# A norm's scaling moved to VectorE, TensorE's last loop written out, and the first tile's start reordered, in a conditioned transformer of two blocks

## The chip, the core and the metric

The kernel runs on one core of a Trainium2 chip. The metric is the device time of one launch in microseconds (us). TensorE multiplies matrices into the PSUM banks, VectorE and ScalarE work elementwise, GpSimd too but on SBUF alone, and SyncE's queue issues all transfers between HBM and SBUF.

## What is computed

Eight sequences of 512 positions with 512 features pass through two blocks, both steered by a condition vector of 128 numbers per sequence. Cut to what matters:

```python
def ada_rmsnorm(x, t, gamma_w, beta_w):                      # block 0, twice
    return (t @ gamma_w.T) * x * rsqrt(mean(x * x) + EPS) + (t @ beta_w.T)
x = x + (t @ attn_alpha_w.T) * attention(ada_rmsnorm(x), W_q, W_k, W_v, W_o)     # 16 heads of 32
x = x + (t @ ffn_alpha_w.T) * ((silu(h @ gate_w.T) * (h @ hidden_w.T)) @ out_w.T + out_b)
# block 1
h = x * ((t @ norm_w.T + 1.0) * rsqrt(mean(x * x) + EPS))    # a gain, no bias
val, gate = split(h @ up_w.T)
hid = val * gelu(gate)                                       # 2048 features
y = act_quant(hid) @ weight_quant(down_w).T                  # 8 bits per position, three levels
x = y + x
```

## The kernel before, in words

A tile is one sequence, held as 4 blocks of 128 features by 512 positions; B = 8 tiles, KT = 4 blocks, JT = 16 blocks of the 2048 hidden features. Three stages run one after the other, each over all eight tiles: A (attention), B (the gated product of block 0), C (block 1). Each engine has its own program, and semaphores join them. A full-precision product is done as three reduced ones: each operand is split into a high part (a Copy to the reduced type, ScalarE, `norm_hi`, `split_up_hi`) and a low part (the difference, `norm_lo`, `split_up_lo`), and 12 matmuls of 128x128 by 128x512 make one output bank.

**The norm of the next tile** (`pool_norm`, L653) is made while the present tile is computed. GpSimd squares and adds the 4 blocks (L240, L248); TensorE sums over partitions (`norm_sum`, L254); VectorE makes four small steps (`norm_start`, L261 to L268) that end in a first guess of the reciprocal root; GpSimd refines it by three Newton rounds of four tiny operations (`norm_newton`, L278 to L284); TensorE spreads the result over the partitions (`norm_rows`, L224), ScalarE copies it to `ss` (`norm_copy`, L293), GpSimd multiplies the four blocks by it (`norm_mul`, L297), ScalarE applies gain and bias (`norm_mod`, L301), then the high and the low part follow (L306, L310). In stage C the bias is a zero.

**Stage C.** For each tile `pe_C` runs 16 steps. A step is `gate_up` and `value_up`, 12 matmuls each (L716). `gate_up` of a step waits for both parts of its weights (`s_uh`, `s_ul`). The up weights stay in SBUF and are split anew for every tile, two steps ahead, into two buffers: ScalarE's L706, then VectorE's L710. After the gate product ScalarE takes the Gelu (L733), VectorE multiplies (L969), ScalarE takes the absolute value (L944), VectorE keeps the maximum (L978). Beside it the tile before is quantised (L982, L989) and multiplied by the three-level weights in four bursts of 16 matmuls (`down_burst`, L881). `norm_sum` stands ahead of step 8 and `norm_rows` ahead of step 10; `norm_copy` follows step 10 on ScalarE, and `norm_mod` and `norm_hi` follow steps 11 to 14 there, ahead of the next `split_up_hi`. A tile begins with `h_ready`, the wait for all high and low parts, and after the maximum of the tile before (L897). TensorE's program for tiles 1 to 6 is a loop of three passes, whose body holds two tiles (L1227); tile 0, tile 7 and the closing work are written out. ScalarE's and VectorE's programs of this stage are written out already. The norm's time in GpSimd's program ends with `norm_lo`; SyncE loads the next x into `xn` after it (L1114).

**The first tile** has a start of its own. SyncE issues x[0] as one transfer of 1 MB (L1150), then W_q, the condition, all seven modulation matrices (1.8 MB, L1153), the output bias, W_k, W_v, W_o. ScalarE squares the four blocks, VectorE adds them (L248); squares 1 to 3 share one buffer, so each waits for the addition before. TensorE runs `norm_sum`, 8 of the 28 modulation products (L1187; each is two records in the trace), `norm_rows`, then `project_first(0)` (Q and K of the first group, L1201), the other 20 modulation products, V (L365), `project_first(1)`. GpSimd does the Newton rounds. VectorE splits W_q (L1286) after `norm_start`, copies the modulations, multiplies four blocks (L297), splits W_k, and only then makes the four low parts (L310).

Of the kernel before, what the change touches and what calls it, by code (L numbers as in the profile page):

```python
# [37 lines left out]
MODS = 7  # L38
# [25 lines left out]
def build(nc, x, wA, wB, wC, wD, modw, cond, outb, out):  # L64
# [5 lines left out]
    with ctx:  # L70
# [76 lines left out]
        s_modld = sem("s_modld")  # L147
        s_raw = [sem(f"s_raw{i}") for i in range(4)]
# [84 lines left out]
        def square(eng, T, kt, pool=False):  # L233
            to = sq if kt else ss
            if kt == 0:
                eng.wait_ge(s_xn, 16 * (T + 1))
            if kt >= 2:
                eng.wait_ge(s_ss, 3 * T + kt - 1)
            if pool:
                eng.tensor_tensor(to[:, :], xn[:, kt], xn[:, kt], ALU.mult).then_inc(s_sq, 1)  # L240
            else:
                eng.activation(to[:, :], xn[:, kt], ACT.Square).then_inc(s_sq, 1)

        def add_squares(eng, T, i):
            eng.wait_ge(s_sq, 4 * T + i + 2)
            if i:
                eng.wait_ge(s_ss, 3 * T + i)
            eng.tensor_tensor(ss[:, :], ss[:, :], sq[:, :], ALU.add).then_inc(s_ss, 1)  # L248
# [404 lines left out]
        def pool_norm(pool, T, par):  # L653

            for kt in range(KT):
                square(pool, T, kt, pool=True)
# [274 lines left out]
        def act_C(act_, t, par, prev=True, cur=True, norm=True):  # L931
            T, s = 2 * B + t, JT * (B + t)

            def step(j, p, j0=False, end=False):
                if not cur:
                    return
                if not end:
                    split_up_hi(act_, s + j + 1, j + 1, 1 - p, rawC, s_wC)
                elif norm:
                    split_up_hi(act_, s + j + 1, 0, 1 - p, rawC, s_wC)  # L940
                at_least(act_, s_am, JT * t + j - (0 if j0 else 1))
                activate(act_, s + j, p, j0, ACT.Gelu)
                act_.wait_ge(s_mul, s + j + 1)
                act_.activation(act[:, p], block(j, par), ACT.Abs).then_inc(s_abs, 1)  # L944

            step(0, 0, j0=True)
            step(1, 1)
            for j in range(2, JT):
                step(j, j % 2, end=(j == JT - 1))
                if prev and j == KT + 2:  # L950
                    act_.wait_ge(s_bf, t)
                    act_.wait_ge(s_xo, KT * (B + t - 1))
                    act_.activation(fac[:, :], bank[N_BANK][:, :], ACT.Copy).then_inc(s_fc, 1)
                if norm and j == C_NORM + 2:
# [173 lines left out]
        def _(pool):  # L1128
# [7 lines left out]
            norm_newton(pool, 0)  # L1136
# [5 lines left out]
            pool_norm(pool, 2 * B + 1, 1)  # L1142
            with pool.Fori(0, B // 2 - 1) as i:
                for par in (0, 1):
                    pool.wait_ge(s_xo, KT * (2 * i + (B + par)))
                    pool_norm(pool, 2 * i + (2 * B + 2 + par), par)
# [34 lines left out]
        def _(pe):  # L1181
# [3 lines left out]
            def modulations(first, last):  # L1185
                for m in range(first, last):
                    mm = pe.matmul(bank[PV_BANK][:, B * m:B * m + B],  # L1187
# [4 lines left out]
            def project_first(g):  # L1192
                for which in range(2):
                    pe.wait_ge(s_wh, which + 1)
                    pe.wait_ge(s_wl, which + 1)
                    to, done = bank_free(pe, JOBS_FIRST, 0, "QK"[which] + str(g))
                    for k in range(12):
                        kt, (a, c) = k // 3, THREE[k % 3]
                        if k % 3 == 0:
                            pe.wait_ge(s_lo, kt + 1)  # L1200
                        mm = pe.matmul(to[:, :], wq[:, a, which, kt, 128 * g:128 * g + 128],  # L1201
                                       h[:, 0, c, kt], start=(k == 0), stop=(k == 11))
                    mm.then_inc(done, 1)
# [10 lines left out]
            project_first(1)  # L1214
# [19 lines left out]
        def _(act_):  # L1234
            square(act_, 0, 0)
            square(act_, 0, 1)
            square(act_, 0, 2)
            square(act_, 0, 3)
# [39 lines left out]
        def _(dve):  # L1278
            for i in range(3):
                add_squares(dve, 0, i)  # L1280
# [8 lines left out]
            weights_lo(0)  # L1289
            src = bank[PV_BANK][:, 0:MODS * KT * B].rearrange("p (m b) -> p m b", b=B)  # L1290
            to = mods[:, :, 0:MODS * KT].rearrange("p b m -> p m b")
            dve.wait_ge(s_mod, 1)
            dve.tensor_copy(to[:, 0:A_A * KT], src[:, 0:A_A * KT]).then_inc(s_modv, 1)
# [8 lines left out]
            dve.wait_ge(s_mod, 2)  # L1302
# [63 lines left out]
```

## Time and profile before

| | before |
|---|---|
| runs | 2832.78, 2833.40, 2834.79 us; median 2833.4 |
| the profiled execution | 2833.47 us, span 2831.7 us |
| TensorE busy | 2777.1 us, 98% |
| weight loads (overlap the matmuls) | 2206.2 us, 78% |
| VectorE, ScalarE, GpSimd busy | 1630.2, 1392.1, 535.7 us |
| stage A, B, C begin near | 60, 912, 1971 us |

The span is the time on the engines; the profiled execution's own time has 1.8 us more around it. Busy shares are averages over stages. A matmul's record is a little longer than its share of a packed row, since records overlap.

### The profile page before, as it was taken

What the parts mean: (1) busy time and instruction counts of PE and PEld (TensorE: products, weight loads), DVE (VectorE), ACT (ScalarE), POOL (GpSimd) and SP (SyncE); (2) the same over time, 40 slices, a digit from 0 to 9 for tenths busy, and PEclk for the clock granted to TensorE, in tenths of its full rate; (3) what the DMA queues carried; (4) which work ended last, traced back from release to release, by engine and by line L of the source; (5) the groups of instructions that cost most, each with busy time, mean ns of one, the idle gap of its engine ahead of it and who ended that gap; (6) DMA issues with size and microseconds to landing.
All of it is one profiled execution on the core that took longest, in us unless ns stands there. A gap on an engine that the chain in (4) does not pass through costs nothing. (4 is left out here: it accounts for less than half of the span.)

```text
span 2831.7 us, 42197 instructions
## 1 busy us (share of the span) xinstructions
PE 2777.1 (98%) x14906; PEld 2206.2 (78%) x14906; DVE 1630.2 (58%) x2447; ACT 1392.1 (49%) x2624; POOL 535.7 (19%) x642
## 2 busy tenths in 40 slices
PE   7999999999999999999999999999999999999998
PEld 6777777777776888888888888888877777777775
DVE  4866866866757443434344434444766666666666
ACT  4866866866867343434343343434434334334331
POOL 2211211211211030302021111203121321321300
PEclk9999999999999999999999999999999999999999
DMA  5323323333334310101010101031100010010001
GB/s 173 85 76 99 97 76 83 104 85 83 92 86 153 111 53 0 52 0 52 0 52 0 52 0 52 15 132 61 49 34 16 30 45 16 30 45 16 30 30 45
DMA packets 51778, 163.48 MB, mean 58 GB/s; under 512 B 8608, under 2 KB 8608, under 8 KB 41888
## 3 DMA queue, kind: packets, MB, share of 16 engines
q1 hardware_dynamic: 51616, 161.26, 18.5%
q8 instruction: 109, 1.79, 0.3%
q14 instruction: 53, 0.43, 0.0%
HBM read 85.73 MB, written 25.17 MB: 39 GB/s over the span
## 5 line engine op out<-in xcount | busy, mean ns | idle before, releaser
L716 PE MATMUL bank<-h,up 128*128 128x512 f32 x6144 | 1434.1, 391 | 10.1 <-issue 10.1
L716 PEld LDWEIGHTS bank<-h,up 128*128 128x128 f32 x6144 | 1149.8, 188 | 253.8 <-issue 14.4
L421 ACT ACTIVATE P<-bank,negmax 128x512 f32<-128x512 f32 x512 | 352.7, 691 | 108.3 <-DVE negmax L410 102.3
L410 DVE TENSOR_REDUCE negmax<-bank 128x1 f32<-128x512 f32 x512 | 341.0, 681 | 83.3 <-PE bank L405 83.3
L733 ACT ACTIVATE act<-bank 128x512 f32<-128x512 f32 x256 | 152.7, 597 | 480.3 <-PE bank L716 342.3
L742 PE MATMUL bank<-hidden,dn 128*128 128x512 f32 x1536 | 367.9, 389 | 0.0
L772 DVE TENSOR_TENSOR prod<-bank,act 128x512 f32<-128x512 f32 x128 | 88.5, 692 | 472.9 <-PE bank L716 472.9
L742 PEld LDWEIGHTS bank<-hidden,dn 128*128 128x128 f32 x1536 | 288.1, 188 | 60.3 <-issue 0.4
L428 PE MATMUL bank<-ident,P 128*128 128x128 f32 x2048 | 309.7, 274 | 10.7 <-ACT ss L293 5.7
L428 PEld LDWEIGHTS bank<-ident,P 128*128 128x128 f32 x2048 | 249.7, 141 | 80.8 <-issue 14.1
L944 ACT ACTIVATE act<-hid 128x512 f32<-128x512 f32 x128 | 80.9, 632 | 365.6 <-DVE hid L969 365.6
L350 PE MATMUL bank<-h,wq 128*128 128x512 f32 x720 | 249.6, 431 | 0.0
L278 POOL TENSOR_TENSOR nrm<-nrm 128x4 f32<-128x4 f32 x72 | 22.6, 314 | 1195.5 <-DVE nrm L268 1191.8
L710 DVE TENSOR_TENSOR up<-rawB,up 128x1024 fp32r<-128x1024 f32 x128 | 167.6, 1310 | 101.9 <-ACT up L706 101.9
L764 ACT ACTIVATE hidden<-prod 128x512 fp32r<-128x512 f32 x128 | 80.7, 631 | 286.2 <-DVE prod L772 286.2
L405 PE MATMUL bank<-QK 96*128 96x512 f32 x512 | 217.1, 425 | 0.9 <-ACT P L421 0.9
L710 DVE TENSOR_TENSOR up<-rawC,up 128x1024 fp32r<-128x1024 f32 x128 | 176.6, 1379 | 58.9 <-ACT up L706 58.9
L969 DVE TENSOR_TENSOR hid<-bank,act 128x512 f32<-128x512 f32 x128 | 88.4, 691 | 200.3 <-PE bank L716 157.1
L310 POOL TENSOR_TENSOR h<-xn,h 128x512 fp32r<-128x512 f32 x92 | 121.4, 1320 | 350.1 <-ACT h L306 348.8
L442 DVE COPY PT<-bank 128x512 f32<-128x512 f32 x256 | 174.3, 681 | 7.7 <-PE bank L428 7.1
L440 ACT ACTIVATE PT<-bank 128x512 f32<-128x512 f32 x256 | 153.4, 599 | 50.1 <-PE bank L428 45.3
L297 POOL TENSOR_TENSOR xn<-xn,ss 128x512 f32<-128x512 f32 x92 | 134.2, 1490 | 230.9 <-ACT ss L293 230.9
(107 smaller groups left out, 2775.1 us busy)
## 6 DMA issues: line engine op xcount, KB each, us to landing
QK<-stage SPq DMA_DIRECT2D x384, 128.0 KB, 2.4
xn<-x SPq DMA_DIRECT2D x24, 1024.0 KB, 4.9
xr<-x SPq DMA_DIRECT2D x24, 1024.0 KB, 4.8
x<-xr SPq DMA_DIRECT2D x16, 1024.0 KB, 3.9
rawB<-wB SPq DMA_DIRECT2D x16, 768.0 KB, 5.9
rawC<-wC SPq DMA_DIRECT2D x16, 512.0 KB, 3.4
out<-xr SPq DMA_DIRECT2D x7, 1024.0 KB, 4.3
rawD<-wD SPq DMA_DIRECT2D x8, 512.0 KB, 5.8
```

The costliest lines, as they stand in the source:

```text
L297: dve.tensor_tensor(xn[:, kt], xn[:, kt], ss[:, :], ALU.mult).then_inc(s_xm, 1)
L350: mm = pe.matmul(bank[PJ_BANK[i]][:, :], wq[:, a, which, kt, 128 * FEATS[g]:128 * FEATS[g] + 128], h[:, 0, c, kt], start=(k == 0), stop=(k ...
L405: pe.matmul(bank[S_BANK[n % 3]][:, :], QK[:, g % 2, 0, hh, 128 * qt:128 * qt + 128], QK[:, g % 2, 1, hh], start=True, stop=True).then_inc( ...
L410: dve.reduce_max(negmax[:, n:n + 1], bank[S_BANK[n % 3]][:, :], AX.X, negate=True).then_inc(s_nm, 1)
L421: act_.activation(P[:, n % 4], bank[S_BANK[n % 3]][:, :], ACT.Exp, bias=negmax[:, n:n + 1], accum_out=sums[:, n // UN % 2, c:c + 1]).then_ ...
L428: mm = pe.transpose(bank[T_BANK[n % 2]][:, 128 * kt:128 * kt + 128], P[:, n % 4, 128 * kt:128 * kt + 128], ident[:, :])
L440: eng.activation(to, src, ACT.Copy).then_inc(s_evA, 1)
L442: eng.tensor_copy(to, src).then_inc(s_evV, 1)
L710: dve.tensor_tensor(up[:, p, 1], raw[:, j, 0:2 * D], up[:, p, 0], ALU.subtract).then_inc(s_ul, 1)
L716: mm = pe.matmul(bank[to][:, :], up[:, p, a, D * half + 128 * kt:D * half + 128 * kt + 128], h[:, par, c, kt], start=(k == 0), stop=(k == 11))
L733: act_.activation(act[:, p], bank[G_BANK][:, :], func).then_inc(s_act, 1)
L742: mm = pe.matmul(bank[Y_BANK[m]][:, :], dn[:, p, a, 128 * m:128 * m + 128], hidden[:, p, c], start=(first and k == 0), stop=(last and k == 2))
```

## The change

For tile 0 x comes in four transfers, one per block, each with a semaphore; ScalarE squares blocks 0 and 2, VectorE squares 1 and 3 and adds, each into a buffer of its own. The Newton rounds of tile 0 run on VectorE. The first two modulation matrices have a transfer of their own, ahead of W_q; the other five follow W_k. VectorE splits W_q after the first modulations' copy and W_k after the four low parts. TensorE takes 8 more modulation products ahead of Q, and the last 12 between Q and K. In stage C the four multiplications by the norm leave GpSimd and the four applications of the gain leave ScalarE: one VectorE instruction per block does both, in steps 11 to 14, and ScalarE's high part of a block stands in the step after, between the Gelu and the absolute value. TensorE's loop over tiles 1 to 6 is written out.

```diff
+        def piece_loaded(eng, kt):
+            eng.wait_ge(s_x0[kt] if kt < KT - 1 else s_xn, 16)
+        def first_squares_even(act_):
+            for kt, to in ((0, ss), (2, Rx)):
+                piece_loaded(act_, kt)
+                act_.activation(to[:, :], xn[:, kt], ACT.Square).then_inc(s_sq0, 1)
+        def first_squares_odd(dve):
+            piece_loaded(dve, 1)
+            dve.tensor_tensor(sq[:, :], xn[:, 1], xn[:, 1], ALU.mult).then_inc(s_sq, 2)
...
+            dve.tensor_tensor(ss[:, :], ss[:, :], sq[:, :], ALU.add).then_inc(s_ss, 1)
+            piece_loaded(dve, 3)
+            dve.tensor_tensor(Of[:, :], xn[:, 3], xn[:, 3], ALU.mult).then_inc(s_sq, 2)
...
+            dve.tensor_tensor(ss[:, :], ss[:, :], Rx[:, :], ALU.add).then_inc(s_ss, 1)
...
+            dve.tensor_tensor(ss[:, :], ss[:, :], Of[:, :], ALU.add).then_inc(s_ss, 1)
+        def norm_scale(dve, T, b, gamma, kt):
+            dve.wait_ge(s_nr, T + 1)
+            dve.scalar_tensor_tensor(out=xn[:, kt], in0=xn[:, kt], scalar=mod(b, gamma, kt), in1=ss[:, :],
+                                     op0=ALU.mult, op1=ALU.mult).then_inc(s_xh, 1)
@@ pool_norm(pool, T, par, scale=True)
             for kt in range(KT):
-                norm_mul(pool, T, kt)
+                if scale:
+                    norm_mul(pool, T, kt)
@@ act_C, step(j)
                 activate(act_, s + j, p, j0, ACT.Gelu)
+                if norm and C_NORM + 4 <= j < C_NORM + 4 + KT:
+                    norm_hi(act_, T + 1, 1 - par, j - C_NORM - 4)
                 act_.wait_ge(s_mul, s + j + 1)
                 act_.activation(act[:, p], block(j, par), ACT.Abs).then_inc(s_abs, 1)
@@ act_C, after step(j)
-                if norm and C_NORM + 3 <= j < C_NORM + 3 + KT:
-                    norm_mod(act_, T + 1, t + 1, C_G, ZERO, j - C_NORM - 3)
-                    norm_hi(act_, T + 1, 1 - par, j - C_NORM - 3)
@@ dve_C, step(j)
                 maximum(j, p)
+                if norm and C_NORM + 3 <= j < C_NORM + 3 + KT:
+                    norm_scale(dve, T + 1, t + 1, C_G, j - C_NORM - 3)
@@ gpsimd: norm_newton(pool, 0) removed; scale=False for T > 2 * B
@@ sync
-            sp.dma_start(flat(xn), x[0]).then_inc(s_xn, 16)
+            for kt in range(KT):
+                sp.dma_start(xn[:, kt], x[0][:, L * kt:L * kt + L]
+                             ).then_inc(s_x0[kt] if kt < KT - 1 else s_xn, 16)
+            sp.dma_start(condT[:, :], cond).then_inc(s_mod0, 16)
+            sp.dma_start(modraw[:, 0:A_A], modw[:, 0:A_A]).then_inc(s_mod0, 16)
             sp.dma_start(raw_qk[:, 0], wA[0]).then_inc(s_raw[0], 16)
-            sp.dma_start(condT[:, :], cond).then_inc(s_modld, 16)
-            sp.dma_start(modraw[:, :, :], modw).then_inc(s_modld, 16)
+            sp.dma_start(raw_qk[:, 1], wA[1]).then_inc(s_raw[1], 16)
+            sp.dma_start(modraw[:, A_A:MODS], modw[:, A_A:MODS]).then_inc(s_modld, 16)
             sp.dma_start(bo[:, :], outb).then_inc(s_modld, 16)
-            sp.dma_start(raw_qk[:, 1], wA[1]).then_inc(s_raw[1], 16)
@@ tensor (modulations from A_A * KT on go to T_BANK[0]; project_first(g) does one of Q, K)
-            pe.wait_ge(s_modld, 48)
+            pe.wait_ge(s_mod0, 32)
             modulations(0, A_A * KT)
             norm_rows(pe, 0, T_BANK[1])
-            project_first(0)
-            modulations(A_A * KT, MODS * KT)
+            pe.wait_ge(s_modld, 32)
+            modulations(A_A * KT, F_B * KT)
+            project_first(0, 0)
+            modulations(F_B * KT, MODS * KT)
+            project_first(0, 1)
...
-            with pe.Fori(0, B // 2 - 1) as i:
-                for par in (1, 0):
-                    pe_C(pe, 2 * i + (2 - par), par)
-            pe_C(pe, B - 1, 1, norm=False)
+            for t in range(1, B):
+                pe_C(pe, t, t % 2, norm=(t < B - 1))
@@ scalar: four squares replaced by first_squares_even; vector: add_squares by first_squares_odd
             norm_start(dve, 0, T_BANK[1])
-            weights_lo(0)
+            norm_newton(dve, 0)
...
             dve.tensor_copy(to[:, 0:A_A * KT], src0[:, 0:A_A * KT]).then_inc(s_modv, 1)
+            weights_lo(0)
             for kt in range(KT):
                 norm_mul(dve, 0, kt)
-            weights_lo(1)
             for kt in range(KT):
                 norm_lo(dve, 0, 0, kt)
+            weights_lo(1)
             weights_lo(2)
```

## Rows read from the trace of the kernel before

**Rows 1.** The page's busy times: engine, us (share of the span), instructions.

```profile
PE 2777.1 (98%) x14906; PEld 2206.2 (78%) x14906; DVE 1630.2 (58%) x2447; ACT 1392.1 (49%) x2624; POOL 535.7 (19%) x642
```

**Rows 2.** Who waited for whom, TensorE: us in total, times, longest.

```profile
PE bank L716 <- issue: 10.1, 9, 2.8
```

**Rows 3.** Timeline, TensorE, stage C: start, us, what, count [idle before].

```profile
2045.47 19.50 PE L716 MATMUL bank<-h,up 128*128 128x512 f32 x84 [1.46 <-issue]
...
2143.74 5.69 PE L716 MATMUL bank<-h,up 128*128 128x512 f32 x24 [0.52 <-issue]
...
2166.93 3.10 PE L716 MATMUL bank<-h,up 128*128 128x512 f32 x12
...
2274.66 4.37 PE L716 MATMUL bank<-h,up 128*128 128x512 f32 x12 [2.82 <-issue]
...
2488.29 2.98 PE L716 MATMUL bank<-h,up 128*128 128x512 f32 x12 [2.69 <-issue]
...
2592.71 3.10 PE L716 MATMUL bank<-h,up 128*128 128x512 f32 x12
...
2697.28 3.10 PE L716 MATMUL bank<-h,up 128*128 128x512 f32 x12
```

**Rows 4.** Timeline, all engines, tile 1, steps 9 to 12.

```profile
2123.06 0.69 DVE L969 TENSOR_TENSOR hid<-bank,act 128x512 f32<-128x512 f32 x1 [1.87 <-PE bank L716]
...
2125.40 1.23 DVE L710 TENSOR_TENSOR up<-rawC,up 128x1024 fp32r<-128x1024 f32 x1
...
2134.36 6.50 POOL L297 TENSOR_TENSOR xn<-xn,ss 128x512 f32<-128x512 f32 x4 [16.00 <-ACT ss L293]
...
2141.59 2.05 DVE L710 TENSOR_TENSOR up<-rawC,up 128x1024 fp32r<-128x1024 f32 x1 [0.18 <-ACT up L706]
```

**Rows 5.** Timeline, all engines, GpSimd, tile 0's last low part of the norm.

```profile
2059.51 1.29 POOL L310 TENSOR_TENSOR h<-xn,h 128x512 fp32r<-128x512 f32 x1 [4.15 <-ACT h L306]
```

**Rows 6.** Instruction transfers, 2062 to 2166 us (tile 1), then 2268 to 2276: packets, MB, share.

```profile
q8 instruction: 4, 0.07, 0.3%
...
q8 instruction: 2, 0.03, 1.8%
```

**Rows 7.** Timeline, all engines, the first 60 us.

```profile
5.84 0.63 ACT L242 ACTIVATE ss<-xn 128x512 f32<-128x512 f32 x1 [3.82 <-DMA xn<-x]
...
9.79 0.69 DVE L248 TENSOR_TENSOR ss<-ss,sq 128x512 f32<-128x512 f32 x1 [0.69 <-ACT sq L242]
...
12.51 0.16 DVE L261 TENSOR_SCALAR nrm<-bank 128x4 f32<-128x4 f32 x1 [2.02 <-PE bank L254]
...
12.89 3.58 PE L1187 MATMUL bank<-condT,modraw 128*128 128x8 f32 x16 [0.42 <-DMA bo<-outb]
12.91 0.17 DVE L266 TENSOR_SCALAR nrm<-nrm 128x4 int32<-128x4 int32 x1
...
18.50 1.12 PE L224 MATMUL bank<-ident,nrm 128*128 128x128 f32 x4 [2.03 <-POOL nrm L284]
...
20.35 2.50 DVE L297 TENSOR_TENSOR xn<-xn,ss 128x512 f32<-128x512 f32 x4 [3.57 <-ACT ss L293]
...
22.77 2.28 DVE L1286 TENSOR_TENSOR wq<-raw_qk,wq 128x2048 fp32r<-128x2048 f32 x1
...
25.80 7.69 PE L1201 MATMUL bank<-h,wq 128*128 128x512 f32 x24 [6.18 <-DVE h L310]
26.02 0.63 ACT L306 ACTIVATE h<-xn 128x512 fp32r<-128x512 f32 x1
...
33.32 5.36 PE L1187 MATMUL bank<-condT,modraw 128*128 128x8 f32 x40
...
51.91 5.60 PE L1201 MATMUL bank<-h,wq 128*128 128x512 f32 x24
```

**Rows 8.** Stretches: TensorE busy (records), granted clock, DMA share, GB/s.

```profile
37.00:38.00 1.00, 1.00 (x6) 0.50 0.95 221
```

**Rows 9.** Timeline, SyncE's queue, stage C.

```profile
2588.53 0.33 SPq L1115 DMA_DIRECT2D xn<-x  x1
```

More of the change, by code:

```diff
@@ L147, in build @@
         s_modld = sem("s_modld")
+        s_mod0 = sem("s_mod0")
+        s_x0 = [sem(f"s_x0{i}") for i in range(KT - 1)]
+        s_sq0 = sem("s_sq0")
         s_raw = [sem(f"s_raw{i}") for i in range(4)]
@@ L230, in mod, with square, add_squares @@
             return mods[:, b, which * KT + kt:which * KT + kt + 1]
-        def square(eng, T, kt, pool=False):
+        def square(pool, T, kt):
             to = sq if kt else ss
             if kt == 0:
-                eng.wait_ge(s_xn, 16 * (T + 1))
+                pool.wait_ge(s_xn, 16 * (T + 1))
             if kt >= 2:
[L238 to L245, printed above, removed]
-            if i:
-                eng.wait_ge(s_ss, 3 * T + i)
-            eng.tensor_tensor(ss[:, :], ss[:, :], sq[:, :], ALU.add).then_inc(s_ss, 1)
+                pool.wait_ge(s_ss, 3 * T + kt - 1)
+            pool.tensor_tensor(to[:, :], xn[:, kt], xn[:, kt], ALU.mult).then_inc(s_sq, 1)
+        def add_squares(pool, T, i):
+            pool.wait_ge(s_sq, 4 * T + i + 2)
+            if i:
+                pool.wait_ge(s_ss, 3 * T + i)
+            pool.tensor_tensor(ss[:, :], ss[:, :], sq[:, :], ALU.add).then_inc(s_ss, 1)
+        def piece_loaded(eng, kt):
[7 more added lines that the diff above has]
+            dve.tensor_tensor(sq[:, :], xn[:, 1], xn[:, 1], ALU.mult).then_inc(s_sq, 2)
+            dve.wait_ge(s_sq0, 1)
+            dve.wait_ge(s_sq, 2)
+            dve.tensor_tensor(ss[:, :], ss[:, :], sq[:, :], ALU.add).then_inc(s_ss, 1)
+            piece_loaded(dve, 3)
+            dve.tensor_tensor(Of[:, :], xn[:, 3], xn[:, 3], ALU.mult).then_inc(s_sq, 2)
+            dve.wait_ge(s_sq0, 2)
+            dve.wait_ge(s_ss, 1)
+            dve.tensor_tensor(ss[:, :], ss[:, :], Rx[:, :], ALU.add).then_inc(s_ss, 1)
+            dve.wait_ge(s_sq, 4)
+            dve.wait_ge(s_ss, 2)
+            dve.tensor_tensor(ss[:, :], ss[:, :], Of[:, :], ALU.add).then_inc(s_ss, 1)
         def norm_sum(pe, T, at):
@@ L651, in dve_A, with pool_norm @@
                     neg_max(dve, b + 1, m - 1)
-        def pool_norm(pool, T, par):
+        def pool_norm(pool, T, par, scale=True):
             for kt in range(KT):
-                square(pool, T, kt, pool=True)
+                square(pool, T, kt)
                 if kt > 0:
@@ L1135, in _ @@
                                base=0, pattern=[[-1, 128]], channel_multiplier=1).then_inc(s_const, 1)
-            norm_newton(pool, 0)
             with pool.Fori(1, B + 1) as T:
@@ L1141, in _ @@
                     pool_norm(pool, 2 * i + (B + 2 - par), par)
-            pool_norm(pool, 2 * B + 1, 1)
+            pool_norm(pool, 2 * B + 1, 1, scale=False)
             with pool.Fori(0, B // 2 - 1) as i:
@@ L1145, in _ @@
                     pool.wait_ge(s_xo, KT * (2 * i + (B + par)))
-                    pool_norm(pool, 2 * i + (2 * B + 2 + par), par)
+                    pool_norm(pool, 2 * i + (2 * B + 2 + par), par, scale=False)
         @block_.sync
         def _(sp):
-            sp.dma_start(flat(xn), x[0]).then_inc(s_xn, 16)
+            for kt in range(KT):
[3 more added lines that the diff above has]
+            sp.dma_start(modraw[:, 0:A_A], modw[:, 0:A_A]).then_inc(s_mod0, 16)
             sp.dma_start(raw_qk[:, 0], wA[0]).then_inc(s_raw[0], 16)
-            sp.dma_start(condT[:, :], cond).then_inc(s_modld, 16)
-            sp.dma_start(modraw[:, :, :], modw).then_inc(s_modld, 16)
+            sp.dma_start(raw_qk[:, 1], wA[1]).then_inc(s_raw[1], 16)
+            sp.dma_start(modraw[:, A_A:MODS], modw[:, A_A:MODS]).then_inc(s_modld, 16)
             sp.dma_start(bo[:, :], outb).then_inc(s_modld, 16)
-            sp.dma_start(raw_qk[:, 1], wA[1]).then_inc(s_raw[1], 16)
             sp.dma_start(raw_vo[:, 0], wA[2]).then_inc(s_raw[2], 16)
@@ L1186, in modulations @@
                 for m in range(first, last):
-                    mm = pe.matmul(bank[PV_BANK][:, B * m:B * m + B],
+                    mm = pe.matmul(bank[PV_BANK if m < A_A * KT else T_BANK[0]][:, B * m:B * m + B],
                                    modraw[:, m // KT, 128 * (m % KT):128 * (m % KT) + 128], condT[:, :],
@@ L1190, in modulations, with project_first @@
                 mm.then_inc(s_mod, 1)
[L1192 to L1203, printed above, removed]
-            pe.wait_ge(s_modld, 48)
+            def project_first(g, which):
+                pe.wait_ge(s_wh, which + 1)
+                pe.wait_ge(s_wl, which + 1)
+                to, done = bank_free(pe, JOBS_FIRST, 0, "QK"[which] + str(g))
+                for k in range(12):
+                    kt, (a, c) = k // 3, THREE[k % 3]
+                    if k % 3 == 0:
+                        pe.wait_ge(s_lo, kt + 1)
+                    mm = pe.matmul(to[:, :], wq[:, a, which, kt, 128 * g:128 * g + 128],
+                                   h[:, 0, c, kt], start=(k == 0), stop=(k == 11))
+                mm.then_inc(done, 1)
+            pe.wait_ge(s_mod0, 32)
             modulations(0, A_A * KT)
             norm_rows(pe, 0, T_BANK[1])
-            project_first(0)
-            modulations(A_A * KT, MODS * KT)
+            pe.wait_ge(s_modld, 32)
[3 more added lines that the diff above has]
+            project_first(0, 1)
             pe.wait_ge(s_wh, 3)
@@ L1213, in _ @@
                 project_v(pe, JOBS_FIRST, 0, tt)
-            project_first(1)
+            project_first(1, 0)
+            project_first(1, 1)
             for n in range(3):
@@ L1234, in _ @@
         def _(act_):
[L1235 to L1238, printed above, removed]
+            first_squares_even(act_)
             def weights_hi(w):
@@ L1278, in _ @@
         def _(dve):
-            for i in range(3):
-                add_squares(dve, 0, i)
+            first_squares_odd(dve)
             def weights_lo(w):
@@ L1288, in _ @@
             norm_start(dve, 0, T_BANK[1])
-            weights_lo(0)
-            src = bank[PV_BANK][:, 0:MODS * KT * B].rearrange("p (m b) -> p m b", b=B)
+            norm_newton(dve, 0)
+            src0, src = (bank[i][:, 0:MODS * KT * B].rearrange("p (m b) -> p m b", b=B) for i in (PV_BANK, T_BANK[0]))
             to = mods[:, :, 0:MODS * KT].rearrange("p b m -> p m b")
             dve.wait_ge(s_mod, 1)
-            dve.tensor_copy(to[:, 0:A_A * KT], src[:, 0:A_A * KT]).then_inc(s_modv, 1)
+            dve.tensor_copy(to[:, 0:A_A * KT], src0[:, 0:A_A * KT]).then_inc(s_modv, 1)
+            weights_lo(0)
             for kt in range(KT):
                 norm_mul(dve, 0, kt)
-            weights_lo(1)
             for kt in range(KT):
                 norm_lo(dve, 0, 0, kt)
+            weights_lo(1)
             weights_lo(2)
@@ L1301, in _ @@
                 stage_lo(dve, JOBS_FIRST, 0, 0, which, which + 1)
-            dve.wait_ge(s_mod, 2)
+            dve.wait_ge(s_mod, 3)
             dve.tensor_copy(to[:, A_A * KT:C_G * KT], src[:, A_A * KT:C_G * KT]).then_inc(s_modv, 1)
```

## The prediction

> **What bounds the kernel now.** I read the page's busy times first: TensorE is busy for 2777.1 of 2831.7 us, and no other engine is above 58% [rows 1]. So what can be won without taking matmuls away lies in the 54.6 us of TensorE's idleness, and in matmuls that run at its lower clock. The sum below is made against the profiled execution's own 2833.47 us, which is 0.1 us from the median of the runs, 2833.4.
>
> Next, who TensorE waits for. Of L716, the up products, the view says "issue", 9 times, 10.1 us, the longest 2.8 [rows 2]. The timeline tells what they are [rows 3]. Seven stand ahead of step 13 of a tile with a following one: 1.46 us in tile 0, and 0.52 in tile 1, a pattern that comes back unchanged in tiles 2 to 6. The other two, 2.82 and 2.69 us, stand at 2271.8 and 2485.6, between tiles 2 and 3 and tiles 4 and 5: there, and nowhere else, TensorE's loop jumps back. 1.46 + 6 x 0.52 + 2.82 + 2.69 = 10.09, so all nine are placed.
>
> Third, the timeline of the first 60 us: TensorE's real work begins at 25.80 [rows 7], behind one chain through all engines.
>
> **Stage C, the jump back.** The loop's two passes back cost more than the idle time: the first 12 matmuls after the first take 4.37 us where 2.98 and 3.10 stand elsewhere [rows 3]. From the start of tile 2 to that of tile 6 is 2592.71 - 2166.93 = 425.78 us for four tiles, with two jumps; a tile with none behind it takes 2697.28 - 2592.71 = 104.57. 425.78 - 4 x 104.57 = **7.5 us** for both jumps. Written out, tiles 2 to 6 follow one another as tile 6 and 7 do now, across the end of the loop, without a gap [rows 3]. The price is code: five written-out transitions must be fetched in time. Tile 1, straight code of one loop pass, brings 4 instruction transfers of 16 KB in 104 us and has no gap from them; at the jump two fall within 8 us [rows 6]. Nothing new that is waited for in straight code shows, so I take the whole 7.5; bounds 0 and 7.5.
>
> The Trainium skill (Runtime: NRT & Kernel Launch, Instruction fetch mechanics) says that a taken branch whose target has left the small instruction buffer stalls until it is fetched, and that straight code is fetched ahead. By that rule the term is the same; stage A's loop should then pay as well, and the view has no such wait for any other line of TensorE than L716 [rows 2]. So the rule alone doesn't give the size, and the row decides.
>
> **Stage C, step 13.** What is late is the low part of the up weights (L710). In an undisturbed step VectorE runs from the product at 2123.06 to the end of L710 at 2126.63, 3.57 us of a step's 5.45 [rows 4] (24 matmuls, 0.227 each: the last of [rows 7] has 5.60 for 24, of which 0.16 is the last record's overhang). In step 11 GpSimd runs its four multiplications, 2134.36 to 2140.86, and L710 ends at 2143.64, having taken 2.05 instead of 1.23; TensorE resumes at 2143.74 [rows 3, 4]. The change takes the 6.5 us off GpSimd. In place of them VectorE gets one instruction a step in steps 11 to 14, four per tile in seven tiles. The trace has no such instruction in stage C; the nearest are two-input ones of 128x512, 0.69 us [rows 4], up to 1.63 if slowed like the 6.50 us' four on GpSimd. With 0.69 the step's chain is 4.26 us, 1.2 under the 5.45. ScalarE loses a pass over the block per step ahead of the weights' high part, and its high part (0.63 [rows 7]) moves to the time in which it waited for the product. So 1.46 + 6 x 0.52 = **4.6 us** go. Cover gone: at 1.9 us for the new instruction the wait is back.
>
> The Trainium skill (SBUF — State Buffer, SBUF: two separate sides) has a rule against this move: a VectorE operation with two SBUF inputs and a GpSimd one that reads SBUF exclude each other for a whole instruction. L710 and L297 above lengthen each other, as it says. By it the new instruction could wait for one low part (1.29 [rows 5]) each time; that is the third rival.
>
> Late next: the last high part now follows step 15's Gelu. From the end of the gate product: Gelu and high part, 0.63 each (the size of [rows 7]), low part 1.29 [rows 5], 2.6 with a handover, against the value product's 12 x 0.227 = 2.73. In tiles 1 to 6 a burst of 16 matmuls comes after that and covers it; tile 0 has none. I take 0.1 us lost once, bounds 0 and 0.6. GpSimd's squares and SyncE's load of xn start about 1 us later, with some 40 us to spare before the norm's sum. Stage C: 7.5 + 4.6 - 0.1 = **12.0 us**.
>
> **The first tile, step by step** (all from [rows 7] unless said).
> - x: all of it is there at 5.8, where ScalarE begins. In four pieces the first come earlier; the last can't be before the same bytes have moved, so 5.8 again (bounds 5.3, 6.5). Behind it VectorE has a square and two additions of 0.69 and handovers, 2.1: the sum stands at 7.9, before it stood at 10.48.
> - norm_sum took 12.51 - 10.48 = 2.0, so 9.9; VectorE's first four small steps 0.65, to 10.6. The 12 Newton operations at 0.2 each (12.51 to 12.91 is two dependent steps) give 13.0; GpSimd ended at 18.5.
> - TensorE must first do its 8 modulations, 3.6 us, from 9.9 to 13.5; the spreading, 1.1, ends at 14.6, before 19.6.
> - VectorE meanwhile copies the modulations and splits W_q: 2.28 from 13.8, until 16.1. ScalarE has the norm's copy by 15.3. So the multiplications begin at 16.1, before 20.35: 4.3 won.
> - They take 2.5, to 18.6, and the low parts follow at once, since W_k's split (2.28, between them before) is behind them: the first at 19.3, Q begins at 19.4, before 25.80. The last high part ended 6.3 after the first multiplication (26.65 - 20.35), so 22.4, its low part 23.1.
> - Q's last three matmuls end at 23.8, or 24.4 at the lower clock. Before, Q and K took 25.80 to 33.32; K's 12 at 0.227 are 2.7, so Q took 4.8, that is 0.4 a matmul: TensorE ran at its lower clock of 1.2 GHz after the idle time, and rose at its end.
> - The 8 modulations ahead of Q wait for their matrices: before, all seven were there at 12.9, and the 2.9 MB of W_q and them had taken 5.84 to 12.9; now W_k's 1 MB is ahead of the last five, so 15.3. They fill 15.3 to 18.9, in time. W_k's split ends at 25.4 and is waited for by nobody if 12 modulations stand between Q and K.
> - 12 modulations, 24 records: 0.13 each as in the block of 40 gives 3.2; at the higher clock alone 2.3, at the lower 4.8. The block of 40 was followed by a granted clock of 0.5 [rows 8], and V, 13.5 us from 38.4 to 51.91, took 48 x 0.227 = 10.9 plus 2.6 for it.
> - So best: 23.8 + 2.3 + K 2.7 + V 10.9 + second group 5.5 = 45.2; worst: 24.4 + 4.8 + K 5.1 + 10.9 + 5.5 = 50.7. Before: 51.91 + 5.60 = 57.5. Gain 12.3 or 6.8. The block of 12 is short against the 3.7 us or so that the block of 40 ran before the clock fell, which speaks for the better half; but Q, paced by the low parts, may not have raised it. I take 47.2: **10.3 us**.
>
> The stacking transfers of Q and K are issued behind K's evacuation as before, and the loads keep their order otherwise; GpSimd's squares for tile 1 start some 4 us earlier, off the path.
>
> Sum: 2833.47 - 12.0 - 10.3 = **2811.2 us**.
>
> **The rivals.**
> 1. The lower clock stays through Q, the 12 modulations and K: gain at the start 6.8, so 2814.7. For it: Q began at that clock for 4.8 us, and TensorE idles between its early pieces still. Against: eight more products fill the idle time. 0.17.
> 2. The gap at the jump isn't the jump's: something that both pairs meet (a transfer of xn is issued late in each tile) holds TensorE, and stays. Then 2811.2 + 7.5 = 2818.7. Against: the same load is issued at 2588.53, 4.2 us ahead of tile 6's begin, where no gap is [rows 3, 9]. 0.05.
> 3. VectorE becomes what steps 13 to 16 wait for: the new instruction waits for GpSimd's low part, 0.69 + 1.29 = 1.98, chain 5.55 against 5.45 and handovers, 0.1 to 0.3 us in 28 steps: up to 8 us back, 2811.2 + 3 to 8, about 2815. Against: the low part now falls after the Gelu, when VectorE is past it. 0.08.
> 4. Slower: the written-out program is not fetched in time. Some 4 instruction transfers per tile [rows 6], six tiles, 24 places where straight code would stop for the 2.8 us of a jump: 67 us, so 2811.2 + 7.5 + 67, near 2880 at worst; it decides from 8 such stops (8 x 2.8 = 22.4) on. Against: tiles 0 and 7 are straight code now, and tile 1 has none. 0.04.
>
> **How the numbers follow.** The forecast as summed has 0.64, rivals 1 to 4 0.17, 0.05, 0.08 and 0.04; 0.02 is left for a start that wins nothing (2821). The range reaches from 2807.5 (best clock, x 0.5 earlier) to 2818 (rival 1 with some of rival 3). A measurement of this kernel can tell 0.2%, 5.7 us, from no change: faster by more than that 0.93, within it 0.03, slower 0.04.
>
> **What would show it.** Right: no "issue" wait on L716 at tile boundaries or ahead of step 13; L710 near 1.23 in step 11; tiles 2 to 7 starting 104.0 us apart; Q beginning near 19.4; the last projection of the start ending between 45 and 51; a new VectorE line of 0.69 us, 28 times. Wrong: a wait of TensorE in steps 12 to 16 released by VectorE, a new gap at an instruction transfer, a start whose Newton rounds or pieces of x take longer than 2.4 and 5.8, or a gap at tile 1's begin above 0.6.

## The result, and the profile after

The changed kernel took 2812.2 us (median of 4 runs, 2810.95 to 2812.66) against 2833.1 for the kernel before (median of 4): a ratio of 0.9925 with a 95% interval of 0.9907 to 0.9942. The forecast was 2811.2. The profiled execution took 2811.8 us, span 2810.0, so 21.7 us less of span than before.

First the page's busy times and TensorE's waits in the changed kernel, the views of [rows 1, 2]. L716 is L745 now, the burst's L881 is L910, and L1219 are the modulation products; the numbers shift by a few lines from run to run.

```profile
PE 2772.4 (99%) x14906; PEld 2206.4 (79%) x14906; DVE 1625.6 (58%) x2489; ACT 1371.0 (49%) x2594; POOL 485.1 (17%) x602
```

```profile
PE bank L1219 <- DMA bo<-outb: 2.3, 1, 2.3
...
PE bank L745 <- issue: 0.7, 1, 0.7
```

Of the nine "issue" waits, 10.1 us, one of 0.7 is left. Stage C on TensorE's timeline (start, us, what, count, [idle before]) stands against [rows 3]:

```profile
1963.33 2.88 PE L745 MATMUL bank<-h,up 128*128 128x512 f32 x12
...
2052.87 3.00 PE L745 MATMUL bank<-h,up 128*128 128x512 f32 x12 [0.68 <-issue]
...
2156.79 3.10 PE L745 MATMUL bank<-h,up 128*128 128x512 f32 x12
...
2260.58 3.10 PE L745 MATMUL bank<-h,up 128*128 128x512 f32 x12
...
2571.98 3.10 PE L745 MATMUL bank<-h,up 128*128 128x512 f32 x12
...
2772.76 5.82 PE L745 MATMUL bank<-h,up 128*128 128x512 f32 x24
```

Tiles 2 to 5 take 2571.98 - 2156.79 = 415.19 us where they took 425.78, and each is 103.8 us, the 104.57 of before less 0.77. From the stage's first matmul (1963.33; 1971.46 before) to the last up products (2772.76; 2794.22 before) stage C won 13.3 us.

The start, TensorE's timeline, against [rows 7]:

```profile
9.44 1.83 PE L277 MATMUL bank<-ones,ss 128*128 128x1 f32 x8 [9.44 <-DVE ss L271]
11.14 3.56 PE L1219 MATMUL bank<-condT,modraw 128*128 128x8 f32 x16
14.55 1.09 PE L227 MATMUL bank<-ident,nrm 128*128 128x128 f32 x4
17.97 3.58 PE L1219 MATMUL bank<-condT,modraw 128*128 128x8 f32 x16 [2.33 <-DMA bo<-outb]
21.40 4.61 PE L1232 MATMUL bank<-h,wq 128*128 128x512 f32 x12
25.85 2.89 PE L1219 MATMUL bank<-condT,modraw 128*128 128x8 f32 x24
28.59 4.45 PE L1232 MATMUL bank<-h,wq 128*128 128x512 f32 x12
32.88 11.04 PE L393 MATMUL bank<-wq,h 128*128 128x512 f32 x48
43.76 5.60 PE L1232 MATMUL bank<-h,wq 128*128 128x512 f32 x24
```

L1232 are the projections: Q from 21.40, K from 28.59, the second group from 43.76, with V (L393) between. The last projection ends at 49.36, before at 57.51: 8.15 us won. K takes 4.3 us where 2.7 is its time at the higher clock, and the table of stretches has a granted clock of 0.57 there, and 1.00 in Q's stretch above it (stretch, length, then busy time and records of TensorE's matmuls, its weight loads, VectorE, ScalarE and GpSimd; then clock, DMA share, GB/s):

```profile
22.00:24.00 2.00, 2.00 (x6) 1.61 (x5) 1.29 (x2) 1.97 (x4) 0.00 (x0) 1.00 0.00 0
...
28.00:30.00 2.00, 2.00 (x9) 1.73 (x9) 1.10 (x2) 0.00 (x0) 0.87 (x1) 0.57 0.18 74
30.00:32.00 2.00, 2.00 (x7) 1.56 (x6) 0.00 (x0) 0.00 (x0) 1.92 (x3) 0.57 0.04 8
```

8.15 + 13.3, and 0.2 in the closing work, are the 21.7 us. So both sums of the prediction were near: 12.0 for stage C, 10.3 for the start. Whether their terms were right is another matter, and the experiments are about that.

### The profile page after: what moved, and what is told of

It reads as the page before. It is cut to its first block, busy times and chain, and to the rows that moved or that the text cites. A ratio compares the mean times of both kernels' runs of the same rounds, so it can differ in the third digit from the quotient of the medians.

```text
span 2810.0 us, 41969 instructions
## 1 busy us (share of the span) xinstructions
PE 2772.4 (99%) x14906; PEld 2206.4 (79%) x14906; DVE 1625.6 (58%) x2489; ACT 1371.0 (49%) x2594; POOL 485.1 (17%) x602
## 4 chain that ended last, share of the span: by engine, by line
PE 95%; ACT 2%; DVE 1%; issue 1%; DMA 0%; SPq 0%; ACTq 0%; DVEq 0%
PE bank L745 50%; PE bank L771 12%; PE bank L456 7%; PE bank L378 5%; PE bank L487 4%; PE bank L910 4%; PE bank L433 4%; PE bank L393 3%; PE bank L537 3%; ACT P L449 1%; PE bank L277 1%; PE bank L497 1%; PE bank L1232 1%; PE bank L227 0%; DMA bo<-outb 0%
## 5 line engine op out<-in xcount | busy, mean ns | idle before, releaser
L745 PE MATMUL bank<-h,up 128*128 128x512 f32 x6144 | 1431.4, 391 | 0.7 <-issue 0.7
L745 PEld LDWEIGHTS bank<-h,up 128*128 128x128 f32 x6144 | 1149.9, 188 | 241.0 <-issue 1.4
L739 DVE TENSOR_TENSOR up<-rawC,up 128x1024 fp32r<-128x1024 f32 x128 | 162.3, 1268 | 30.1 <-ACT up L735 30.1
L735 ACT ACTIVATE up<-rawB 128x1024 fp32r<-128x1024 f32 (+1 forms) x128 | 134.1, 1048 | 13.3 <-PE bank L745 13.3
```

The costliest lines, as they stand in the source:

```text
L735: act_.activation(up[:, p, 0], raw[:, j, 0:2 * D], ACT.Copy).then_inc(s_uh, 1)
L739: dve.tensor_tensor(up[:, p, 1], raw[:, j, 0:2 * D], up[:, p, 0], ALU.subtract).then_inc(s_ul, 1)
L745: mm = pe.matmul(bank[to][:, :], up[:, p, a, D * half + 128 * kt:D * half + 128 * kt + 128], h[:, par, c, kt], start=(k == 0), stop=(k == 11))
```

## The experiments

**The three parts alone.** Each is the kernel before with one part of the change, edits as in the diff above.

```diff
start_only:   all of the first tile's edits; TensorE's loop and the norm's scaling as before
scale_only:   norm_scale, scale=False and the moved norm_hi; the rest as before
unroll_only:
-            with pe.Fori(0, B // 2 - 1) as i:
-                for par in (1, 0):
-                    pe_C(pe, 2 * i + (2 - par), par)
-            pe_C(pe, B - 1, 1, norm=False)
+            for t in range(1, B):
+                pe_C(pe, t, t % 2, norm=(t < B - 1))
```

> The kernel before with the first tile's start alone changed. Theory (three independent gains: start 8.2, TensorE's loop 7.5, step 13 with its tiles' ends 5.9 us): 2833.1 - 8.2 = 2824.9, the last projection of the start ends at 49.4 us, and stage C shows its nine issue waits, 10.1 us. Rival (the gains are joined: the stalls of stage C depend on when the tiles' transfers fall): the start gains 8 but the waits in stage C change by more than 1 us in sum.

> The kernel before with the norm's scaling on VectorE alone (loop and start as before). Theory: the waits ahead of step 13 go, 0.78 us in each of tiles 1 to 6 (0.52 idle and 0.26 of refilling) and 1.2 net in tile 0, together 5.9: 2833.1 - 5.9 = 2827.2, with both waits at the jump left, 2.8 and 2.7. Rival (VectorE is then what the step waits for): a gain under 3 us, waits of TensorE in steps 12 to 16.

> The kernel before with TensorE's loop written out alone. Theory (the jump costs it): 2833.1 - 7.5 = 2825.6, no wait at the starts of tiles 3 and 5, seven waits ahead of step 13 left, 4.6 us. Rival (what stops TensorE there is the transfer of xn that is in flight at each tile's end, or the pair of tiles, not the jump): no gain, the two waits stay. Rival (code that is fetched too late): slower than before.

Measured (kernel before beside them: 2833.45): start_only 2825.1, ratio 0.9971 (0.9960 to 0.9982); scale_only 2820.4, 0.9954 (0.9940 to 0.9967); unroll_only 2825.5, 0.9974 (0.9964 to 0.9984). The first and the third are as expected. The second won 13.0 us where 5.9 were expected, and 5.9 and the 7.5 of the jumps make 13.4. The three gains are 8.4 + 13.0 + 8.0 = 29.4 us, the whole change 20.9: some 8 us are won by two parts, each alone. scale_only has TensorE's loop, and yet no wait at its first jump, which stands ahead of tile 3, nor at its second:

```profile
2265.61 3.40 PE L887 MATMUL bank<-q,wdq 128*128 128x512 bf16 x15
2269.07 3.01 PE L722 MATMUL bank<-h,up 128*128 128x512 f32 x12
2271.92 0.60 PE L903 MATMUL bank<-ident,mx 128*128 128x128 f32 x4
```

In unroll_only the seven waits ahead of step 13 stand alone, as expected:

```profile
PE bank L716 <- issue: 4.5, 7, 1.5
```

**What the jump waits for.** In the kernel before, SyncE issues the load of the next xn, 1 MB, 0.9 us before the tile's last burst of TensorE, and the code behind the jump is fetched at 2271 to 2272, when the burst has nearly ended. Timeline of TensorE and SyncE's queue, and the one instruction transfer of that microsecond (packets, MB, share of 16 engines), kernel before:

```profile
2267.31 0.33 SPq L1115 DMA_DIRECT2D xn<-x  x1
...
2268.22 3.63 PE L881 MATMUL bank<-q,wdq 128*128 128x512 bf16 x16
```

```profile
q8 instruction: 1, 0.02, 6.0%
```

late_load takes the data out of the way and leaves the loop.

```diff
             if following is not None:
                 sp.wait_ge(s_lo, 4 * (T + 2))
+                sp.wait_ge(s_G, JT * (B + t + 1) + 3)
                 sp.dma_start(flat(xn), following).then_inc(s_xn, 16)
```

> The kernel before; in stage C SyncE loads the next xn only after step 2 of the next tile, so no transfer of x is in flight at the jump. If the jump itself costs the time: same as before, 2833, waits of 2.8 and 2.7 at the jumps. If the fetch at the jump queues behind the 1 MB of xn: the waits shrink to below 1 us and the time to 2828 to 2830.

Measured: 2827.4, ratio 0.9980 (0.9971 to 0.9989). TensorE's timeline at the first jump, and its waits:

```profile
2269.63 3.40 PE L881 MATMUL bank<-q,wdq 128*128 128x512 bf16 x15
2272.97 3.01 PE L716 MATMUL bank<-h,up 128*128 128x512 f32 x12
```

```profile
PE bank L716 <- issue: 5.6, 8, 1.5
```

Both waits at the jumps are gone. The eight that are left are the seven ahead of step 13 and one of 1.0 us in tile 1, at 2092.18. That one has another cause, as far as the trace tells: with the load, GpSimd's squares and additions come later and overlap VectorE's maximum (L978, 1.78 us instead of 0.69) and its low part (L710, 2.06 instead of 1.23), which ends at 2092.08. So the jump alone isn't the cause, and the prediction's account of it doesn't hold.

**The loop put back into the changed kernel.** The edit is unroll_only's, backwards.

> The changed kernel with TensorE's loop over tiles 1 to 6 put back. Theory now (the 7.5 us were a fetch of code that queued behind the 1 MB of xn; the later low part of the norm moves that transfer behind the fetch, so the loop costs only the two jumps, 0.2 to 0.4 us each): 2812.2 + 0.6 = 2812.8, no issue wait above 0.5 us at a jump. Rival (the prediction's own accounting: the jump costs 7.5 wherever the loop stands): 2819.7.

Measured: 2813.4 (2811.62 to 2813.47), ratio 0.9931 (0.9917 to 0.9945), with the changed kernel at 0.9925 (0.9907 to 0.9942): nothing that can be told apart. The profiled spans are 2809.8 and 2810.0. Timeline of TensorE around the first jump in after_looped, and SyncE's load:

```profile
2256.45 3.63 PE L910 MATMUL bank<-q,wdq 128*128 128x512 bf16 x16
2260.32 2.99 PE L745 MATMUL bank<-h,up 128*128 128x512 f32 x12 [0.24 <-DVE up L739]
...
2366.96 0.60 PE L926 MATMUL bank<-ident,mx 128*128 128x128 f32 x4
...
2470.87 0.60 PE L926 MATMUL bank<-ident,mx 128*128 128x128 f32 x4
```

```profile
2256.74 0.33 SPq L1145 DMA_DIRECT2D xn<-x  x1
```

The load is issued 0.3 us behind the burst's begin instead of 0.9 ahead of it, since the norm's last low part, for which it waits, is made about a microsecond later. The first jump costs 0.24 us of idle time; tile 4, at whose end the second stands, takes 103.9 us from one transposition (L926) to the next, as against the 103.8 of straight code. The code is fetched early in the burst here, between 2257 and 2258:

```profile
q8 instruction: 1, 0.02, 8.2%
```

**Data put back in the way.** Five needless transfers of 1 MB between HBM tensors, in tiles 1 to 5, in the looped and in the written-out form of the changed kernel.

```diff
+                if prev:
+                    sp.wait_ge(s_act, JT * (B + t) + 16)
+                    sp.dma_start(x1[t], x1[0]).then_inc(s_extra, 16)
                 sp.wait_ge(s_lo, 4 * (T + 2))
                 sp.dma_start(flat(xn), following).then_inc(s_xn, 16)
```

> The changed kernel with TensorE's loop put back, and in tiles 1 to 5 one needless transfer of 1 MB between two HBM tensors, issued once the last Gelu of the tile is done, so that data is in flight where the old load of xn was when the loop jumps. It is added work: 5 transfers, no engine needs their result. Theory (the fetch of code at the jump queues behind data): the two waits at the jumps are back, 2 to 4 us each and more than in the unlooped twin; 2813.4 + 5 to 9 = 2818 to 2822. Rival (VectorE's or ScalarE's lateness at the tile's end made the waits before): no waits at the jumps, 2813.

> The changed kernel, TensorE's program written out as it is, with the same five needless transfers of 1 MB. Theory: straight code is fetched well ahead, so data in flight at the tile's end costs nothing: 2812.2 as changed, no wait of TensorE at the starts of tiles 3 and 5. Rival (the extra transfers delay loads that are needed, or code is fetched late here too): waits in both this and its looped twin, 2815 or more.

Measured: extra_looped2 2818.4, ratio 0.9948 (0.9935 to 0.9962); extra_straight2 2812.0, 0.9926 (0.9912 to 0.9940). TensorE's and SyncE's timelines of extra_looped2:

```profile
2253.55 0.57 SPq L1147 DMA_DIRECT2D x<-x  x1
...
2255.24 3.63 PE L911 MATMUL bank<-q,wdq 128*128 128x512 bf16 x16
...
2261.07 2.99 PE L746 MATMUL bank<-h,up 128*128 128x512 f32 x12 [2.20 <-issue]
...
2471.29 4.58 PE L746 MATMUL bank<-h,up 128*128 128x512 f32 x12 [2.39 <-issue]
```

TensorE's waits on L746 in extra_straight2, where the one of 0.7 is tile 1's of the changed kernel:

```profile
PE bank L746 <- issue: 0.7, 1, 0.7
```

With data in flight both waits are back in the loop, 2.2 and 2.4 us, and the written-out program doesn't feel the same transfers. That settles it from both sides: a wait at the jump needs a jump and data issued ahead of the fetch, here 1 MB each time; other amounts were not tried. In the changed kernel's straight code the last instruction transfer before tile 3 lies at 2251 us, more than 9 us before the tile begins at 2260.58.

The starts of the single transfers show the order. In the kernel before, the packets of xn run from 0.06 to 3.56 us behind the burst's begin and the fetch starts at 3.55; at its second jump 3.49 and 3.42; in start_only 3.49 and 3.49, then 3.28 and 3.21. In extra_looped2 it starts at 3.0 and 3.1. In scale_only, late_load, after_looped and mul_only, with nothing ahead, it starts at 0.4 to 0.7. At all fourteen jumps of these seven kernels TensorE's next matmul begins 1.8 to 2.0 us after that fetch has landed, so the restart follows the fetch.

**Taking only the multiplication off GpSimd.** `norm_mod` and `norm_hi` stay in ScalarE's program behind steps 11 to 14.

```diff
+                if norm and C_NORM + 3 <= j < C_NORM + 3 + KT:
+                    norm_mul(dve, T + 1, j - C_NORM - 3)
...
-            pool_norm(pool, 2 * B + 1, 1)
+            pool_norm(pool, 2 * B + 1, 1, scale=False)
```

> The kernel before; the four multiplications by the norm move from GpSimd to VectorE in steps 11 to 14, while gain and high part stay on ScalarE where they were, so the last low part and with it the load of xn come when they did. Theory: the waits ahead of step 13 go (5.9 us) and both waits at the jumps stay (2.8 and 2.7): 2827.5. Rival (taking work off GpSimd is what freed the jump): both go, 2820.5 as with the whole scaling part.

Measured: 2838.7, ratio 1.0021 (1.0012 to 1.0031): 0.2% slower than before, which neither theory had. TensorE's waits, and tile 1 on the timeline of all engines:

```profile
PE bank L717 <- DVE up L711: 13.8, 8, 1.9
```

```profile
2144.86 0.69 DVE L979 TENSOR_TENSOR mx<-mx,act 128x512 f32<-128x512 f32 x1
2145.46 0.68 DVE L297 TENSOR_TENSOR xn<-xn,ss 128x512 f32<-128x512 f32 x1
2146.18 0.81 ACT L301 ACTIVATE xn<-xn,mods 128x512 f32<-128x512 f32 x1 [1.62 <-DVE xn L297]
2147.03 0.63 ACT L306 ACTIVATE h<-xn 128x512 fp32r<-128x512 f32 x1
2147.57 1.04 ACT L707 ACTIVATE up<-rawC 128x1024 fp32r<-128x1024 f32 x1
...
2148.64 1.47 DVE L711 TENSOR_TENSOR up<-rawC,up 128x1024 fp32r<-128x1024 f32 x1 [2.50 <-ACT up L707]
```

ScalarE takes its work in order: it now waits 1.62 us for VectorE's multiplication, and the split of the next up weights (L707), which stands behind, comes late by that and by the two passes. VectorE, which has made it late, waits 2.50 us for it in turn. So where the work that depends on VectorE stands in ScalarE's program is no detail of the change. Without it and without the folded gain, the move off GpSimd turns one wait of 0.52 us per tile into one of 1.67; no run has one of the two alone, so their shares are not known. In this kernel too the load of xn falls behind the burst's begin (2276.71 against 2275.88), and no wait stands at its jump.

**The start.**

```diff
mods_spread:
-            modulations(F_B * KT, MODS * KT)
...
                 project_v(pe, JOBS_FIRST, 0, tt)
+                if tt < 3:
+                    modulations(F_B * KT + 4 * tt, F_B * KT + 4 * tt + 4)
one_x:
-            for kt in range(KT):
-                sp.dma_start(xn[:, kt], x[0][:, L * kt:L * kt + L]).then_inc(...)
+            sp.dma_start(flat(xn), x[0]).then_inc(s_xn, 16)
```

> The changed kernel with the last 12 modulation products in blocks of 4 behind the first three V products instead of one block of 12 between Q and K. Theory (the block of 12 is what TensorE's clock falls behind, 0.57 granted from 28 to 32 us): no fall of the clock after Q, K takes 2.7 us instead of 4.3, the start ends about 1.7 to 2 us earlier, 2810.4. Rival (Q's own paced 12 matmuls leave the clock low): K still takes over 4 us, 2812.

> The changed kernel with x[0] in one transfer of 1 MB, squares and additions split as changed. Theory (the last of the four pieces was used at 7.20 us where the one transfer was complete at 5.84, so the pieces lose 1.4 on the last and the squares behind one transfer take 3.5 instead of 2.1): the sum of squares is done at 9.4 as now, same, 2812 +- 1. Rival (the pieces bring what they are for): the sum of squares comes 1 us or more later.

Measured: mods_spread 2811.5, ratio 0.9923 (0.9909 to 0.9936); one_x 2811.7, 0.9925 (0.9911 to 0.9939). Neither differs from the changed kernel. TensorE's timeline of mods_spread:

```profile
20.81 5.03 PE L1232 MATMUL bank<-h,wq 128*128 128x512 f32 x12
26.22 2.98 PE L1232 MATMUL bank<-h,wq 128*128 128x512 f32 x12 [0.38 <-issue]
29.07 3.00 PE L393 MATMUL bank<-wq,h 128*128 128x512 f32 x12
```

K takes 2.85 us instead of 4.3 and the granted clock stays at 1.00 in all stretches from 26 us on, so the block of 12 small modulation products was what the clock had fallen behind; best2 below, which spreads them too, also has 2.85. Of the 1.45 us only 0.8 reach the end of the start (its first scores begin at 48.37 against 49.20), since K now waits 0.38 us, until W_k's split has ended at 26.13, and the products among V take 0.2 us more in all; in the spans nothing is seen of it (2809.9 and 2810.0). In one_x VectorE's last addition begins at 8.79 us, in the changed kernel at 8.60:

```profile
5.92 0.63 ACT L256 ACTIVATE ss<-xn 128x512 f32<-128x512 f32 x1 [3.89 <-DMA xn<-x]
...
8.79 0.69 DVE L271 TENSOR_TENSOR ss<-ss,Of 128x512 f32<-128x512 f32 x1
...
15.62 3.51 PE L1217 MATMUL bank<-condT,modraw 128*128 128x8 f32 x16
...
20.50 5.31 PE L1230 MATMUL bank<-h,wq 128*128 128x512 f32 x12 [1.37 <-DVE h L338]
```

The four transfers bring 0.2 us to the sum of squares. Their last piece is used at 7.20 us, where the one transfer is complete at 5.9. And they cost elsewhere: in one_x the second block of modulation products begins at 15.62 instead of 17.97, and Q at 20.50 instead of 21.40. Q ends at 25.65 even so, 0.2 us earlier, as it takes 5.15 us instead of 4.45.

**Two attempts to go below the changed kernel.**

```diff
hi_first2 (act_C):
+                if norm and j == JT - 1:
+                    norm_hi(act_, T + 1, 1 - par, KT - 1)
                 activate(act_, s + j, p, j0, ACT.Gelu)
best2: hi_first2, mods_spread and one_x together
```

> The changed kernel; in step 15 ScalarE makes the last high part before the Gelu instead of after it. Theory: tile 1's beginning no longer waits for GpSimd's last low part (0.68 us idle in the changed kernel), nothing else moves: span 0.7 to 0.9 shorter, 2811.4. Rival: the Gelu then comes late and a wait at the next gate product takes its place in seven tiles.

> The changed kernel with the three small ones together: x[0] in one transfer, the last 12 modulation products in fours behind V's, the last high part before the Gelu. Theory (0.8 at the start and 0.7 at tile 1, little of the first lost in stage A): 2810.9, below every other. Rival (each is under what the measurement tells): 2812.

Measured: hi_first2 2812.1, ratio 0.9928 (0.9915 to 0.9942); best2 2811.9, 0.9925 (0.9911 to 0.9938). Both are the same as the changed kernel. Timeline of all engines, hi_first2, end of tile 0:

```profile
2049.98 0.74 DVE L324 SCALAR_TENSOR_TENSOR xn<-xn,mods,ss 128x512 f32<-128x512 f32 x1
...
2050.82 0.63 ACT L334 ACTIVATE h<-xn 128x512 fp32r<-128x512 f32 x1 [1.05 <-DVE xn L324]
...
2051.53 1.47 POOL L338 TENSOR_TENSOR h<-xn,h 128x512 fp32r<-128x512 f32 x1 [4.31 <-ACT h L334]
...
2053.10 3.01 PE L745 MATMUL bank<-h,up 128*128 128x512 f32 x12 [0.67 <-issue]
```

The last high part waits for VectorE's scaling, not for its place behind the Gelu: put first, ScalarE idles 1.05 us and it begins no earlier. The wait at tile 1 stays at 0.67.

## Why the prediction was right, and where it wasn't

**The number** was right, 2811.2 for 2812.2, and faster as forecast. Two terms were off in opposite ways, a gain of 1.3 us too little for stage C and of 2.15 too much for the start, and one had the wrong reason. That the sum came within a microsecond is in part luck.

**The jump back, 7.5 us.** The size was right: tiles 2 to 5 gave back 425.78 - 415.19 = 10.6, of which 4 x 0.77 belong to step 13. That it was all won is luck: the change took away both the jump and what lay ahead of its fetch, and either would have done. The reason was not. I had two things together at those two places, a jump and a load of 1 MB, and credited the jump alone. The case against my rival 2, that the same load stands ahead of tile 6 without a gap, only shows that the load alone does nothing; it was read as if it showed that the jump alone does everything. And the decisive step was on my list: "GpSimd's squares and SyncE's load of xn start about 1 us later, with some 40 us to spare". I costed that shift by who needs xn, at nothing, and didn't ask what the load had been in the way of. By late_load, after_looped and the pair with extra transfers, writing out TensorE's program brings nothing that is told apart here once the scaling has moved (spans 2810.0 and 2809.8), and 8.0 us without it. The comparison of stage A's loop with the rule of the Trainium skill (Runtime: NRT & Kernel Launch, Instruction fetch mechanics), that a taken branch out of the buffered code stalls, had hinted at it: the rule gave a stall per jump, while TensorE has no issue wait outside L716 in the kernel before, though stage A's loop jumps back six times. The runs put the cost of a jump with nothing in the way at up to about 0.2 us idle, and at 2.2 to 2.9 behind data. From the burst's begin to the transposition behind it straight code takes 6.22 us (2257.30 to 2263.52), after_looped 6.70 and 6.34, the kernel before 10.61 and 9.13, so the two jumps cost 0.6 and 7.3 us in all.

**Step 13, 4.6 us.** Right in mechanism, small in size: 0.77 per tile went instead of 0.52, since the idle time shown leaves out what the refilling costs (the 22.65 us from the norm's rows to the burst became 21.88). Over six tiles that is 1.5 us more. The new instruction took 0.75 us, 28 times, instead of the 0.69 assumed, and TensorE had no wait for it in steps 12 to 16; L710's successor in step 11 took 1.22, as said. That the move works rests on the high part's new place and on the folded gain, which the prediction costed only as a relief of ScalarE; mul_only, which lacks both, is slower than the kernel before.

**Tile 1's beginning, 0.1 us**, was 0.68, just beyond the bound of 0.6 given. GpSimd's low part took 1.53 there, not 1.29, and the high part before it waited 0.38 for VectorE.

**The start, 10.3 us**, was 8.15, inside its bounds. Mis-sized were the last piece of x (5.8; used at 7.20), so that the sum of squares stood at 9.3 instead of 7.9; the modulation matrices (15.3; 17.97, and the 8 products behind them then began Q at 21.40 instead of 19.4). From Q's begin to the end of the second group the forecast had 27.8 us and the run 27.96, so the miss is Q's late begin. Within that stretch the clock at K, of rival 1, came true for K and not for V; the 12 products before K took 2.74. The Newton rounds took 2.3 us on VectorE, as costed. V ran wholly at the higher clock, as forecast. The prediction read Q at the lower clock from 0.4 us a matmul and then let the low parts pace it. In the changed kernel Q's matmuls from the second to the eighth stand 0.43 us apart, as K's do at a granted clock of 0.50 (28.5 to 31 us), and each of the low parts (ready at 20.17, 21.36, 22.73 and 24.10) is there before its three matmuls begin; the stretches' clock column has 1.00 for Q all the same. So the spacing and the column disagree there, and the run doesn't say why.

**The rivals.** 3 and 4 are out: no wait of TensorE in steps 12 to 16 for the scaling, and no gap in written-out code even with five more transfers of 1 MB. 1 holds for K and, by the spacing, for most of Q, not for the 12 products, and it moved nothing outside the start's bounds. 2 named the right partner, the load of xn, but as a cause that stays; the change moved it.

**Two slips in the working.** The range's lower end, 2807.5, doesn't follow from its two terms: 2811.2 - 2.0 - 0.5 is 2808.7. And by rival 4's own sum six stops, not eight, make the kernel slower: 2811.2 + 7.5 + 6 x 2.8 is 2835.5. Neither touches the forecast.

## What to carry to other kernels

When a wait stands where two things coincide, a change that touches both proves nothing about either: take one away at a time, and put the other back. A shift of a microsecond in when a transfer is issued deserves the question what it was in front of, the code of a looping engine among it, not only who waits for its data. And when work moves between engines that take it in order, it is the place of the dependent instruction in the third engine's program that can decide.

## What the runs showed of the hardware that I had not expected

- An instruction fetch at a jump came behind data that was issued before it. It started 0.4 to 0.7 us into the last burst when nothing was ahead (after_looped, between 2257 and 2258, burst from 2256.45), and 3.0 to 3.6 us into it behind 1 MB that was issued 0.9 to 1.7 us before the burst (the kernel before, 2271 to 2272 with the burst from 2268.22; extra_looped2, 2258 to 2259 with the burst from 2255.24). Issued 0.1 to 0.8 us behind the burst's begin, the same 1 MB did no harm (scale_only, after_looped, mul_only).
- An idle time of 2.2 to 2.9 us was followed by TensorE's lower clock in three cases of six: 12 matmuls took 4.37, 4.18 and 4.58 us behind one of the two jumps of the kernel before, of start_only and of extra_looped2 (idle 2.82, 2.71 and 2.39; granted clock 0.64 to 0.68 over the 4.2 to 4.8 us that follow), and 2.98 to 3.00 behind the other (2.69, 2.91 and 2.20; granted clock 1.00).
- Four transfers of 256 KB from one queue had their last piece in use 1.3 us later than one of 1 MB over the same data (7.20 and 5.92). SyncE was at their issue from 0.75 to 2.57 us, for the one transfer from 0.75 to 1.14; no run tells this from other causes.
